# A graph layer on one core: TensorE waits once a chunk for the last of VectorE's sums, in place of four waits for its parts

## The chip, the cores and the metric

The kernel runs on one core of a Trainium2 chip. The time is that of the device for one launch, in microseconds (us); lower is better. It takes one launch and no arithmetic on the host.

## The reference

```python
h = jnp.maximum(_layernorm(x, axis=-1), 0.0)          # x: 8192 x 256, float32
a = adj.astype(x.dtype)                               # adj: 8192 x 8192, int32 of 0 and 1
deg = jnp.sum(a, axis=1, keepdims=True)
x1 = a @ h / deg
out = x + jnp.concatenate([x1, h], axis=1) @ weight + bias   # weight: 512 x 256
```

Nearly all of the arithmetic is the product of the 8192 x 8192 adjacency matrix with a matrix of 256 columns.

## The kernel before, in words

**Setup.** The kernel first makes the right-hand side: layer norm and relu of x, the products with the two halves of the weight, and from the first of these the right-hand combinations of a Strassen-like scheme, which stay in SBUF as `forms` (seven right-hand matrices B11, T1, B22, B21, T3, T2, T4, each as a high and a low fp16 part side by side, 256 columns, with a column of ones more where the row sums `deg` are wanted, hence 257). The second of these products is added to x and kept in the output in DRAM.

**The large product.** `adj` is gone through in NP = 32 row pairs p, each in CHUNKS = 4 chunks c. A chunk is numbered n = 4p + c. For each chunk three engines work one behind the other:

- POOL (GpSimd) starts the transfers of `adj` into `stage` (three slots; `load_next`, which issues at L308 four DMAs a half pair). The second half of the next pair is asked for when VectorE has transposed chunk c = 1 (`blocks_ready`); behind it in POOL's order stands `combine` (L207 to L214), which adds up the seven finished products of the pair before.
- VectorE (DVE) makes the seven left-hand matrices of the chunk in `ring`, which has two buffers, b = c % 2. In this order: `blocks` with m = 0 (L667, a transpose that gives A11 and A12, signal `first_ready`); `blocks` with m = 1 (L671, a transpose that gives A21 and A22, signal `blocks_ready`); `left_sum` 0 (L679, S1, signal `s1_ready`); `left_sum` 1 (L683, S2 and S3, signal `s23_ready`); `left_sum` 2 (L687, S4, signal `s4_ready`). L667 overwrites A11 and A12 once TensorE has done with those of chunk n - 2 (`used_a`); L671 waits until TensorE has done with all of chunk n - 2 (`used_b`). Ahead of chunk c = 3 VectorE runs `finish` of the pair before (L707 to L714), which waits for POOL's `combine`.
- TensorE (PE) runs in each chunk seven products of eight matmuls (all at L950), each matmul with a weight load (PEld) of its own that is issued while the matmul before it runs. Their order in the loop is A11·B11 and A12·B21 (into `acc_a`), S1·T1 (`acc_b`), A22·T4 and S2·T2 (`acc_a`), S3·T3 (`acc_b`), S4·B22 (`acc_c`). So S4, the last thing that VectorE makes, is also the last that TensorE reads.

Each of these engines keeps its own program order; the semaphores alone tie them. In `chunk`, TensorE waits at four places for VectorE:

```python
pe.wait_ge(first_ready, n + 1)     # ahead of A11 and A12
pe.wait_ge(s1_ready, n + 1)        # ahead of S1
pe.wait_ge(s23_ready, n + 1)       # ahead of S2
pe.wait_ge(s4_ready, n + 1)        # ahead of S4
```

`free(i)` waits in a pair's first chunk for ScalarE's evacuation of the accumulators. TensorE's pairs 0 and 1 are written out, with p a Python integer; pairs 2 to 30 are a loop (`with pe.Fori(2, NP - 1) as p`), where p is a register; pair 31 is written out again, its last two chunks in another order of products (`last_chunks`). POOL's loop covers pairs 2 to 28, and its pairs 29 to 31 are written out.

Of the kernel before, what the change touches and what calls it, by code (L numbers as in the profile page):

```python
# [5 lines left out]
def graph_layer_kernel(nc: bass.Bass, x: bass.AP, adj: bass.AP, weight: bass.AP, bias: bass.AP, out: bass.AP):  # L6
# [60 lines left out]
    with ctx:  # L67
# [6 lines left out]
        def sem(name):  # L74
            return ctx.enter_context(nc.semaphore(name))
# [92 lines left out]
        first_ready = sem("first_ready")  # L168
        blocks_ready = sem("blocks_ready")
        s1_ready = sem("s1_ready")  # L170
        s23_ready = sem("s23_ready")
        s4_ready = sem("s4_ready")
# [17 lines left out]
        def rest(j):  # L190

            return j + 1 if j < LATE[0] else max(LATE[0], j + 1 - (LATE[1] - LATE[0]))

        def after(eng, s, v):

            if not isinstance(v, int) or v > 0:
                eng.wait_ge(s, v)
# [705 lines left out]
        def _(pe):  # L903
# [40 lines left out]
            def product(c, left, right, to, fresh):  # L944

                y, w0, b = c // 2, CW * (c % 2), c % 2
                width = 257 if to in (M5, M3) else 256
                for w in range(CW):
                    for e in range(2):
                        last = nc.tensor.matmul(acc[to], ring_e[:, b, left, w, :, e],  # L950
                                                forms[:, 2 * (8 * y + w0 + w) + e, right, 0:width],
                                                start=(fresh and c == 0 and w == 0 and e == 0),
                                                stop=(c == CHUNKS - 1 and w == CW - 1 and e == 1),
                                                skip_group_check=True)
                return last

            def chunk(p, c):

                n = p * CHUNKS + c
                first, end = c == 0, c == CHUNKS - 1  # L960
                final = isinstance(p, int) and p == NP - 1

                def free(i):
                    if first:
                        after(pe, evac, p * 5 + (i - 5))

                def done(ins):
                    if end:
                        ins.then_inc(acc_done, 1)

                if isinstance(p, int) and p == 0:
                    pe.wait_ge(form_ready, 8 * c + 8)
                    pe.wait_ge(form_rest, rest(8 * c + 7))
                pe.wait_ge(first_ready, n + 1)
                free(1)
                product(c, A11, B11, M1, True)
                product(c, A12, B21, M2, False).then_inc(used_a, 1)
                if isinstance(p, int) and p == 0:
                    pe.wait_ge(blocks_ready, n + 1)
                    product(c, A22, T4, M4, True)  # L980
                if isinstance(p, int) and p == 0 and first:
                    pe.wait_ge(g_out, NQ)
                    pe.wait_ge(z_done, NQ)
                pe.wait_ge(s1_ready, n + 1)
                free(2)
                done(product(c, S1, T1, M5, True))
                free(3)
                if not isinstance(p, int) or p > 0:
                    product(c, A22, T4, M4_LAST if final else M4, True)
                pe.wait_ge(s23_ready, n + 1)  # L990
                done(product(c, S2, T2, M6, final))
                free(4)
                done(product(c, S3, T3, M7, True))
                pe.wait_ge(s4_ready, n + 1)
                free(5)
                product(c, S4, B22, M3, True).then_inc(used_b, 1)

# [53 lines left out]
            for c in range(CHUNKS):  # L1051
                chunk(0, c)
            for c in range(CHUNKS):
                chunk(1, c)
            with pe.Fori(2, NP - 1) as p:
                for c in range(CHUNKS):
                    chunk(p, c)
# [27 lines left out]
```

## Time and profile before

| | us |
|---|---|
| median of 3 runs | 900.82 |
| lowest and highest | 900.18, 901.47 |
| the profiled execution's own time | 901.22 |
| its span in the profile | 899.5 |

TensorE is busy in 99% of the span, VectorE in 90%, POOL in 53%, ScalarE in 19%; the granted TensorE clock is 1.00 over the span. In the page, the busy time of a matmul is counted to its modelled end, so that successive matmuls overlap: the distance of two starts tells how long one takes, not its mean duration. In a timeline, a row's first number is the start of the first of the instructions that are merged in it, the second the time to the end of the last.

### The profile page before, as it was taken

What the parts mean: (1) busy time and instruction counts of PE and PEld (TensorE: products, weight loads), DVE (VectorE), ACT (ScalarE), POOL (GpSimd) and SP (SyncE); (2) the same over time, 40 slices, a digit from 0 to 9 for tenths busy, and PEclk for the clock granted to TensorE, in tenths of its full rate; (3) what the DMA queues carried; (4) which work ended last, traced back from release to release, by engine and by line L of the source; (5) the groups of instructions that cost most, each with busy time, mean ns of one, the idle gap of its engine ahead of it and who ended that gap; (6) DMA issues with size and microseconds to landing.
All of it is one profiled execution on the core that took longest, in us unless ns stands there. A gap on an engine that the chain in (4) does not pass through costs nothing.

```text
span 899.5 us, 21060 instructions
## 1 busy us (share of the span) xinstructions
PE 891.9 (99%) x8102; PEld 792.5 (88%) x8102; DVE 807.8 (90%) x1060; ACT 173.7 (19%) x334; POOL 477.5 (53%) x607
## 2 busy tenths in 40 slices
PE   8999999999999999999999999999999999999998
PEld 6899988888888888888888888888888888888887
DVE  7999999888898898898889888889898888889997
ACT  6999810011111111100011111111100011111110
POOL 3799964455545444555454554454454545554431
PEclk9999999999999999999999999999999999999999
DMA  8964789999999999999999999999999999999941
GB/s 231 243 170 127 161 176 213 219 221 213 206 190 196 198 194 195 191 191 182 198 193 202 195 190 192 178 196 198 194 193 189 190 194 197 198 191 193 187 85 36
DMA packets 93848, 168.78 MB, mean 188 GB/s; under 512 B 10496, under 2 KB 12288, under 8 KB 93824
## 3 DMA queue, kind: packets, MB, share of 16 engines
q0 software_dynamic: 69632, 134.23, 82.2%
q1 hardware_dynamic: 23312, 33.58, 13.1%
q10 hardware_dynamic: 880, 0.66, 0.2%
q8 instruction: 14, 0.23, 0.1%
q14 instruction: 10, 0.08, 0.0%
HBM read 285.87 MB, written 16.78 MB: 336 GB/s over the span
## 4 chain that ended last, share of the span: by engine, by line
PE 84%; DVE 12%; DMA 2%; issue 1%; ACT 1%; POOL 0%; SPq 0%; POOLq 0%
PE acc_a L950 47%; PE acc_b L950 24%; PE acc_c L950 12%; DVE forms L621 3%; DVE ring L608 2%; DVE stage L615 2%; DVE acc_c L587 2%; DMA stage<-in_adj_dram 1%; PE acc_b L1022 1%; DVE ring L667 1%; DVE ring L671 1%; PE p_max L950 0%; DVE ring L679 0%; DMA out_dram<-stage 0%; ACT ring L384 0%
## 5 line engine op out<-in xcount | busy, mean ns | idle before, releaser
L950 PE MATMUL acc_a<-forms,ring 128*128 128x256 f16 x4064 | 484.7, 272 | 0.3 <-DVE ring L683 0.3
L950 PEld LDWEIGHTS acc_a<-forms,ring 128*128 128x128 f16 x4064 | 396.3, 98 | 48.6 <-DVE ring L683 0.6
L308 POOL DMA_DIRECT2D stage<-in_adj_dram x256 | 148.9, 584 | 232.9 <-DVE ring L671 210.6
L950 PE MATMUL acc_b<-forms,ring 128*128 128x257 f16 (+1 forms) x2048 | 266.2, 273 | 0.1
L950 PEld LDWEIGHTS acc_b<-forms,ring 128*128 128x128 f16 x2048 | 199.9, 98 | 24.8 <-DVE ring L679 0.6
L671 DVE STREAM_TRANSPOSE ring<-stage 128x1024 uint32<-128x1024 uint32 x128 | 155.9, 1218 | 36.5 <-PE acc_c L950 36.2
L464 ACT ACTIVATE work<-acc_a 128x512 f32<-128x512 f32 x64 | 38.1, 596 | 665.3 <-PE acc_a L950 665.3
L683 DVE TENSOR_TENSOR ring<-ring 128x2048 f16<-128x2048 f16 x128 | 158.8, 1241 | 4.3
L667 DVE STREAM_TRANSPOSE ring<-stage 128x1024 uint32<-128x1024 uint32 x128 | 158.4, 1237 | 1.5 <-DMA stage<-in_adj_dram 1.5
L950 PE MATMUL acc_c<-forms,ring 128*128 128x257 f16 x1024 | 133.7, 273 | 0.0
L323 POOL TENSOR_TENSOR work<-work,biasb 128x512 f32<-128x512 f32 x32 | 42.7, 1333 | 138.3 <-DMA work<-out_dram 138.3
L687 DVE TENSOR_TENSOR ring<-ring 128x1024 f16<-128x1024 f16 x128 | 108.3, 846 | 4.4
L950 PEld LDWEIGHTS acc_c<-forms,ring 128*128 128x128 f16 x1024 | 99.4, 97 | 13.2
L679 DVE TENSOR_TENSOR ring<-ring 128x1024 f16<-128x1024 f16 x128 | 93.4, 730 | 4.3
L207 POOL TENSOR_TENSOR work<-work 128x896 f32<-128x896 f32 x31 | 65.4, 2109 | 5.1 <-ACT work L464 4.8
L212 POOL TENSOR_TENSOR work<-work 128x256 f32<-128x256 f32 x31 | 40.8, 1316 | 2.4
L384 ACT ACTIVATE ring<-stage,work 128x256 f32<-128x256 f32 x64 | 34.8, 592 | 3.8 <-DVE work L564 3.7
L922 PE MATMUL acc_a<-ring 128*128 128x256 f16 x256 | 33.0, 273 | 0.7 <-DVE stage L615 0.5
L922 PE MATMUL acc_b<-ring 128*128 128x256 f16 x256 | 33.4, 273 | 0.1
L302 POOL TENSOR_TENSOR work<-work 128x256 f32<-128x256 f32 x32 | 24.8, 776 | 15.7 <-ACT work L403 15.6
L714 DVE SCALAR_TENSOR_TENSOR work<-work,rdeg 128x256 f32<-128x256 f32 x62 | 27.4, 483 | 4.0
L410 ACT ACTIVATE forms<-work 128x896 f16<-128x896 f32 x32 | 30.3, 947 | 2.8 <-POOL work L305 2.7
(84 smaller groups left out, 543.9 us busy)
## 6 DMA issues: line engine op xcount, KB each, us to landing
stage<-in_adj_dram POOLq DMA_DIRECT2D x256, 512.0 KB, 9.0
out_dram<-stage SPq DMA_DIRECT2D x64, 128.0 KB, 2.3
work<-out_dram SPq DMA_DIRECT2D x128, 64.0 KB, 3.1
out_dram<-work SPq DMA_DIRECT2D x124, 64.0 KB, 1.7
stage<-in_x_dram SPq DMA_DIRECT2D x60, 128.0 KB, 3.2
stage<-in_x_dram ACTq DMA_DIRECT2D x4, 64.0 KB, 3.0
stage<-in_x_dram SPq DMA_DIRECT2D x4, 64.0 KB, 2.9
ring<-in_L_gnn_weight_dram SPq DMA_DIRECT2D x2, 128.0 KB, 3.3
```

The costliest lines, as they stand in the source:

```text
L207: step(1, eng.tensor_tensor(pc[:, :, 0:H], pc[:, :, 0:H], pc[:, :, H:2 * H], ALU.add))
L212: step(5, eng.tensor_tensor(cb[:, 1:4:2], cb[:, 4:6], pc[:, M5:M5 + 1, 0:H].broadcast_to([P, 2, H]), ALU.subtract))
L308: pool.dma_start(stage[K * q:K * q + K, slot], adj_v[p, y, q]).then_inc(staged[slot], 16)
L323: pool.tensor_tensor(zt[:, :, :], zt[:, :, :], biasb[:, :].rearrange("p (a f) -> p a f", a=1).broadcast_to([P, 2, FO]), ALU.add)\
L464: nc.scalar.activation(dst, src, ACT.Copy).then_inc(evac, 1)
L667: nc.vector.transpose(ring_u[:, b, A11:A12 + 1], stage_u[:, slot, 0, :, :, w:w + CW])\
L671: nc.vector.transpose(ring_u[:, b, A21:A22 + 1], stage_u[:, slot, 1, :, :, w:w + CW])\
L679: nc.vector.tensor_tensor(ring[:, b, S1], ring[:, b, A21], ring[:, b, A22], ALU.add)\
L683: nc.vector.tensor_tensor(ring[:, b, S3:S2 + 1:S2 - S3], ring[:, b, A11:S1 + 1:S1 - A11], ring[:, b, A21:A11 + 1:A11 - A21], ALU.subtract) ...
L687: nc.vector.tensor_tensor(ring[:, b, S4], ring[:, b, A12], ring[:, b, S2], ALU.subtract)\
L922: nc.tensor.matmul(out[:, u], hT[:, j % 2, a, u, c, :], wparts[:, 0, c, cols], start=(u == 0 and c == 0 and a == 0), stop=False, skip_grou ...
L950: last = nc.tensor.matmul(acc[to], ring_e[:, b, left, w, :, e], forms[:, 2 * (8 * y + w0 + w) + e, right, 0:width], start=(fresh and c == ...
```

## The change

Where p is a register (pairs 2 to 30), TensorE waits once, at the head of the chunk, for `s4_ready`, and the waits for `first_ready`, `s1_ready`, `s23_ready` and the later one for `s4_ready` are gone. VectorE signals the four in this order, so the last includes the other three. Pairs 0, 1 and 31 keep their waits.

```diff
                     if end:
                         ins.then_inc(acc_done, 1)
 
+                whole = not isinstance(p, int)
+                if whole:
+                    pe.wait_ge(s4_ready, n + 1)
                 if isinstance(p, int) and p == 0:
                     pe.wait_ge(form_ready, 8 * c + 8)
                     pe.wait_ge(form_rest, rest(8 * c + 7))
-                pe.wait_ge(first_ready, n + 1)
+                if not whole:
+                    pe.wait_ge(first_ready, n + 1)
                 free(1)
                 product(c, A11, B11, M1, True)
                 product(c, A12, B21, M2, False).then_inc(used_a, 1)
@@ -981,17 +985,20 @@
-                pe.wait_ge(s1_ready, n + 1)
+                if not whole:
+                    pe.wait_ge(s1_ready, n + 1)
                 free(2)
                 done(product(c, S1, T1, M5, True))
                 free(3)
                 if not isinstance(p, int) or p > 0:
                     product(c, A22, T4, M4_LAST if final else M4, True)
-                pe.wait_ge(s23_ready, n + 1)
+                if not whole:
+                    pe.wait_ge(s23_ready, n + 1)
                 done(product(c, S2, T2, M6, final))
                 free(4)
                 done(product(c, S3, T3, M7, True))
-                pe.wait_ge(s4_ready, n + 1)
+                if not whole:
+                    pe.wait_ge(s4_ready, n + 1)
                 free(5)
                 product(c, S4, B22, M3, True).then_inc(used_b, 1)
```

On TensorE, in the body of the loop, one chunk (c = 1, and alike c = 2 and 3) before. Two rows of `acc_a` with a wait are A11 and S2, the one of `acc_b` is S1, the one of `acc_c` is S4:

```order
-L974 REGISTER_ALU
-L950 MATMUL acc_a<-forms,ring 128x256 [waits first_ready]
-L950 MATMUL acc_a<-forms,ring 128x256 x15
-L950 MATMUL acc_b<-forms,ring 128x257 [waits s1_ready]
-L950 MATMUL acc_b<-forms,ring 128x257 x7
-L950 MATMUL acc_a<-forms,ring 128x256 x8
-L950 MATMUL acc_a<-forms,ring 128x256 [waits s23_ready]
-L950 MATMUL acc_a<-forms,ring 128x256 x7
-L950 MATMUL acc_b<-forms,ring 128x256 x8
-L950 MATMUL acc_c<-forms,ring 128x257 [waits s4_ready]
-L950 MATMUL acc_c<-forms,ring 128x257 x7
```

The same chunk with the change:

```order
+L973 REGISTER_ALU
+L950 MATMUL acc_a<-forms,ring 128x256 [waits s4_ready]
+L950 MATMUL acc_a<-forms,ring 128x256 x15
+L950 MATMUL acc_b<-forms,ring 128x257 x8
+L950 MATMUL acc_a<-forms,ring 128x256 x16
+L950 MATMUL acc_b<-forms,ring 128x256 x8
+L950 MATMUL acc_c<-forms,ring 128x257 x8
```

The wait for `s4_ready` has moved ahead by the 48 matmuls of six products; the matmuls themselves and their order are as they were. On VectorE, ScalarE, POOL and SP no instruction and no wait is moved.

## Rows read from the trace of the kernel before

**Rows 1.** The page: busy time of each engine, and its largest group.
```profile
PE 891.9 (99%) x8102; PEld 792.5 (88%) x8102; DVE 807.8 (90%) x1060; ACT 173.7 (19%) x334; POOL 477.5 (53%) x607
...
L950 PE MATMUL acc_a<-forms,ring 128*128 128x256 f16 x4064 | 484.7, 272 | 0.3 <-DVE ring L683 0.3
```

**Rows 2.** Timeline of PE, 405 to 432 us: pair 12, chunk starts; columns start, us, instruction.
```profile
405.50 1.91 PE L950 MATMUL acc_a<-forms,ring 128*128 128x256 f16 x16
407.25 1.05 PE L950 MATMUL acc_b<-forms,ring 128*128 128x257 f16 x8
...
411.64 1.91 PE L950 MATMUL acc_a<-forms,ring 128*128 128x256 f16 x16
...
423.90 1.91 PE L950 MATMUL acc_a<-forms,ring 128*128 128x256 f16 x16
...
430.03 1.91 PE L950 MATMUL acc_a<-forms,ring 128*128 128x256 f16 x16
```

**Rows 3.** Timeline of DVE, 405 to 430 us, pair 12; in brackets idle before, releaser.
```profile
405.70 1.25 DVE L671 STREAM_TRANSPOSE ring<-stage 128x1024 uint32<-128x1024 uint32 x1 [0.77 <-PE acc_c L950]
...
408.97 0.69 DVE L687 TENSOR_TENSOR ring<-ring 128x1024 f16<-128x1024 f16 x1
...
416.88 0.23 DVE L707 TENSOR_SCALAR rdeg<-deg,dscale 128x2 f32<-128x2 f32 x1 [0.58 <-POOL work L214]
...
422.62 0.69 DVE L687 TENSOR_TENSOR ring<-ring 128x1024 f16<-128x1024 f16 x1
...
427.91 0.69 DVE L687 TENSOR_TENSOR ring<-ring 128x1024 f16<-128x1024 f16 x1
```

**Rows 4.** Timeline of POOL, 405 to 430 us, pair 12.
```profile
407.60 2.36 POOL L308 DMA_DIRECT2D stage<-in_adj_dram  x4 [2.87 <-DVE ring L671]
409.97 2.11 POOL L207 TENSOR_TENSOR work<-work 128x896 f32<-128x896 f32 x1
```

**Rows 5.** Timeline of PE, 160 to 182 us: pair 2, chunks 0 and 3.
```profile
160.25 1.91 PE L950 MATMUL acc_a<-forms,ring 128*128 128x256 f16 x16
...
178.64 1.91 PE L950 MATMUL acc_a<-forms,ring 128*128 128x256 f16 x16
```

**Rows 6.** Timeline of DVE, 160 to 210 us: S4 of pairs 2 and 3.
```profile
162.08 0.69 DVE L687 TENSOR_TENSOR ring<-ring 128x1024 f16<-128x1024 f16 x1
...
181.05 0.69 DVE L687 TENSOR_TENSOR ring<-ring 128x1024 f16<-128x1024 f16 x1
...
204.67 0.69 DVE L687 TENSOR_TENSOR ring<-ring 128x1024 f16<-128x1024 f16 x1
```

**Rows 7.** Timelines of DVE and PEld, 155 to 156.1 us: a wait that ends late.
```profile
155.10 0.69 DVE L679 TENSOR_TENSOR ring<-ring 128x1024 f16<-128x1024 f16 x1
...
155.84 0.34 PEld L950 LDWEIGHTS acc_b<-forms,ring 128*128 128x128 f16 x4 [0.21 <-DVE ring L679]
```

**Rows 8.** Timelines of POOL, 258 to 265 and 577 to 585 us: pairs 6 and 19.
```profile
262.01 2.37 POOL L308 DMA_DIRECT2D stage<-in_adj_dram  x4 [3.32 <-issue]
...
580.61 2.37 POOL L308 DMA_DIRECT2D stage<-in_adj_dram  x4 [4.20 <-issue]
```

**Rows 9.** Timelines of DVE and PE, 590 to 600 us: pair 19, chunk 3.
```profile
595.59 0.69 DVE L687 TENSOR_TENSOR ring<-ring 128x1024 f16<-128x1024 f16 x1
...
595.59 1.91 PE L950 MATMUL acc_a<-forms,ring 128*128 128x256 f16 x16
```

**Rows 10.** Timeline of DVE, 822 to 855 us: S4 of chunk 1, pairs 29 and 30.
```profile
825.92 3.26 DVE L687 TENSOR_TENSOR ring<-ring 128x1024 f16<-128x1024 f16 x1
...
850.45 3.26 DVE L687 TENSOR_TENSOR ring<-ring 128x1024 f16<-128x1024 f16 x1
```

**Rows 11.** Timelines of POOL and PE, 822 to 832 us: pair 29.
```profile
826.51 2.11 POOL L207 TENSOR_TENSOR work<-work 128x896 f32<-128x896 f32 x1
...
828.59 1.91 PE L950 MATMUL acc_a<-forms,ring 128*128 128x256 f16 x16
```

**Rows 12.** Timeline of PE, 0 to 12 us: the first matmuls of the program.
```profile
2.51 5.30 PE L1022 MATMUL acc_b<-work 128*128 128x256 f16 x24 [2.51 <-POOL forms L289]
```

## The prediction

> **What bounds the kernel now.** I read the page first. TensorE is busy 99% of the span, and its largest group, the 4064 matmuls into `acc_a`, sat idle for 0.3 us in all ahead of them [rows 1]. So in the loop TensorE never waits, and the time is the number of matmuls times the distance between their starts. VectorE is busy 90%, so it is the engine that comes next, with little to spare.
>
> The timelines of a pair tell how much. I took pair 12 for the loop's settled part. TensorE's chunks start at 405.50, 411.64, 423.90 (chunk 3) and 430.03 (the next pair's chunk 0) [rows 2]: a pair takes 430.03 - 405.50 = 24.53 us and a chunk 6.13. VectorE ends S4 of chunk 1 at 408.97 + 0.69 = 409.66, that is 1.98 us before TensorE starts that chunk; S4 of chunk 3 at 423.31, 0.59 before; S4 of the next chunk 0 at 428.60, 1.43 before [rows 2, 3]. This lead over the **start** of the chunk is what decides the change. Before, S4 was needed only behind 48 matmuls, 48 x 0.109 = 5.25 us later.
>
> What sets the lead: L671 of a chunk starts 0.20 us after TensorE has left the chunk two before (405.70 against 405.50), and L707 of `finish` waits for POOL's sums (416.88, 0.58 idle) [rows 2, 3]. Both are tied to TensorE's own pace, so in the settled part the leads repeat from pair to pair. What breaks the pattern is found by taking, for each of the 116 chunks of the loop, the end of L687 against the start of the chunk. There are three places, below.
>
> **What the change removes.** Three waits a chunk, 348 in the loop. Sixteen matmuls with no wait among them take 407.25 - 405.50 = 1.75 us, 0.1094 each; a pair's 224 take 24.53, 0.1095 each [rows 2]. At 0.1094 the pair would be 24.51, so its waits together cost 0.02 us by these rows, 0.7 us over 29 pairs; with the rows' rounding of 0.01 us in 1.75 it may be 0.16 us a pair, 4.6 us in all. I take 0: weight loads are issued while the matmul before them runs and the waits hang on them, and TensorE's queue shows no gap at them. Both ends stay for the range, the nearer one with more weight.
>
> **What it adds.** The wait at the chunk's head. Where S4 ends after the chunk's scheduled start, TensorE stands still by that lateness plus the time from signal to start. A wait that did end late tells the latter: L679 ends at 155.79, the weight load behind it starts at 155.84 [rows 7], so 0.05; with rounding I take 0.06. Behind the waiting instruction on TensorE stands everything, ScalarE's evacuations wait for it later, and VectorE's L671 of the chunk after next too; a stall therefore shifts the whole rest of the program once, and gives VectorE the same time as lead, up to the settled leads, where VectorE waits for TensorE again.
>
> 1. *Pair 2, the loop's first.* VectorE comes out of setup behind TensorE. S4 of chunk 0 ends at 162.77, the chunk starts at 160.25: 2.52 late. S4 of chunk 3 ends at 181.74, the chunk starts at 178.64: 3.10 late [rows 5, 6]. VectorE isn't waiting for TensorE there, so a stall of 2.58 at chunk 0 doesn't delay chunk 3's S4, and there 0.58 more are paid: together 3.10 + 0.06 = **3.16 us**. The lateness isn't paid again: from chunk 3 of pair 2 to that of pair 3 VectorE takes 204.67 - 181.05 = 23.62 us [rows 6], less than TensorE's 24.53, so without the stall it would catch up 0.91 a pair, and with 3.16 gained it is at the settled lead from pair 3 on.
> 2. *Pairs 6 and 19.* POOL issues the four DMAs at 580.61, with "issue" as what ended the idle time [rows 8]; in pair 12 they started 407.60 - 405.50 = 2.10 after the pair's start [rows 2, 4], and pair 19's start is 595.59 - 3 x 6.13 = 577.20 [rows 9], so here it is 3.41: 1.3 late. `combine` stands behind them, `finish` waits for it, and S4 of chunk 3 ends at 596.28, 0.69 after the chunk's start at 595.59 [rows 9]. Cost 0.69 + 0.06 = 0.75. Pair 6 has the same late issue (262.01, "issue") [rows 8]. VectorE is there still catching up; once the stall of pair 2 has settled it, its lateness would be that of pair 19. 2 x 0.75 = **1.50 us**. That it comes again in the same pairs I take from the two being of one size; none or four of them are the bounds, 0 and 3.0.
> 3. *Pairs 29 and 30.* Here POOL's program is written out, and its L207 starts at 826.51, while L687 of chunk 1 (from 825.92) is under way; L687 takes 3.26 in place of 0.69 and ends at 829.18, against a chunk start at 828.59 [rows 10, 11]: 0.59 late. In pair 12 L207 started at 409.97, after L687 had ended at 409.66 [rows 3, 4]. Pair 30 shows the 3.26 again at 850.45 [rows 10], 24.53 later, against a start 24.53 later. Cost 2 x (0.59 + 0.06) = **1.30 us**. What holds VectorE is over when POOL's operation is (826.51 + 2.11 = 828.62).
>
> The Trainium skill, page "SBUF — State Buffer", section "SBUF: two separate sides", says that VectorE and GpSimd share a port pair as an exclusive lock, which a VectorE operation with two SBUF inputs wants too when GpSimd reads SBUF, and that the loser blocks for the whole instruction. The trace agrees (3.26 in place of 0.69). By that rule the collision depends on the order of VectorE and POOL alone, which the change leaves, and the 1.30 stay in the sum; were it chance, they would go and the sum be 4.66.
>
> **The sum.** 3.16 + 1.50 + 1.30 - 0 = 5.96 us. Against the profiled execution's own time: 901.22 + 5.96 = 907.2; that execution stands 0.4 above the median of the runs, 900.82, so against the median **906.8 us**, 0.7% more. Nothing is late next: chunk 3's lead of 0.59 is the smallest of the settled ones, and a stall adds to it.
>
> **The rivals.**
>
> *A. The waits themselves cost time* (faster). Place: the 348 removed waits. Price: at most 4.6 us by the rounding above. It decides the sign where the stalls come to less than that, that is if a wait costs over 5.96 / 348 = 17 ns, or if VectorE's lateness in pair 2 is mostly gone. Against it: 4.6 / 348 is 13 ns, and 0.02 us a pair is what the rows show at face value. With the pair 2 stall gone it gives 900.82 + 2.8 - 4.6 = 899.0.
>
> *B. No change.* The lateness at pair 2 belongs to this execution only, and the rest too. Against: the runs before agree within 1.3 us, but they would do so with any VectorE lead, since part-wise waits hide it. Time 900.8 to 902.
>
> *C. TensorE's clock falls in the stall of pair 2.* The first 24 matmuls of the program, after an idle stretch of 2.51 us, take 5.30 us, 0.221 each [rows 12], against 0.109 in the loop: the 1.2 GHz level against 2.4. The stall of 2.58 would be TensorE's longest idle stretch since. If as many matmuls were slow again, 24 x 0.112 = 2.7 us are lost, of which 0.58 lie where TensorE would wait for chunk 3 anyway: + 2.1, 908.9. Against: the program's start followed a longer rest than the profile shows, and TensorE is busy all but without a break ahead of pair 2 (99% of the span) [rows 1].
> The Trainium skill, page "TensorE: Matmul & The Clock Gate", section "HAM oscillation — how this bites in real kernels", warns that a matmul stream broken by long idle gaps finds its clock halved behind each. By it the sum would be C's, 908.9.
>
> *D. The collision of 3. comes in every pair.* L207 starts only 0.31 us after L687's end in pair 12. If the new wait moved the two against each other, each of the 29 pairs would pay 0.65, 27 x 0.65 = 17.6 more: 924.4. Against: both are released by VectorE's L671, not by TensorE.
>
> **How the numbers follow.** My forecast 0.70 (904 to 908); A 0.02; B 0.06; C 0.12; D and other repeated stalls 0.10. The range, 904.6 to 909.3, takes in the forecast with POOL's late issues left out (905.3) or doubled (908.3), part of the waits' cost, and C; B, D and A are left out. A difference under about 0.2% (1.8 us) can't be told from none in this kernel. Faster by more than that: A, 0.02. Within: B, 0.06. Slower: the rest, 0.92.
>
> **What would show it.** In the new profile: matmuls of `acc_a` with some 6 us idle before them, released by VectorE's L687 (its line as before); one gap of about 2.6 us near 160 us and one of about 0.6 at chunk 3 of the same pair; then none until pair 6, one of 0.75 there and in pair 19, two of 0.65 in chunk 1 of pairs 29 and 30. Chunk starts 24.53 apart in between, and the granted clock at 1.00. It is wrong if gaps stand in every pair (D), if matmuls behind the first gap start 0.22 apart (C), or if a pair takes less than 24.5 (A).

## The result, and the profile after

The changed kernel takes 906.15 us (median of 6 runs, 905.31 to 908.61), the kernel before 900.70 beside it: ratio 1.0064, 95% interval 1.0049 to 1.0079. It is slower by 5.45 us; 906.8 had been forecast. The profiled execution took 908.61, and it is one of the two out of six whose mean granted clock was 0.998; the four at 1.000 took 905.31 to 906.24. One execution of a kernel of the experiments ran in a slower state (1032.52 us at a mean clock of 0.852, with 24 matmuls added ahead of pair 2), and it is left out of every comparison.

The page of the changed kernel, engines and largest group, as [rows 1] before:

```profile
PE 893.8 (99%) x8102; PEld 792.5 (87%) x8102; DVE 814.6 (90%) x1060; ACT 173.4 (19%) x334; POOL 474.7 (52%) x607
...
L950 PE MATMUL acc_a<-forms,ring 128*128 128x256 f16 x4064 | 485.9, 273 | 4.9 <-DVE ring L687 4.6
```

The group that had 0.3 us of idle time ahead of it has 4.9, and 4.6 of them end with VectorE's L687, the maker of S4. TensorE now waits where it never had. The waits of this group for L687, in all, with their count and the longest:

```profile
PE acc_a L950 <- DVE ring L687: 4.6, 5, 2.4
```

Five places, and the timelines of TensorE show them. Pair 2, where [rows 5] had chunk starts at 160.25 and 178.64:

```profile
159.46 1.04 PE L950 MATMUL acc_c<-forms,ring 128*128 128x257 f16 x8
162.95 3.06 PE L950 MATMUL acc_a<-forms,ring 128*128 128x256 f16 x16 [2.44 <-DVE ring L687]
165.80 1.62 PE L950 MATMUL acc_b<-forms,ring 128*128 128x257 f16 x8
...
170.75 1.91 PE L950 MATMUL acc_a<-forms,ring 128*128 128x256 f16 x16
...
189.15 1.91 PE L950 MATMUL acc_a<-forms,ring 128*128 128x256 f16 x16
```

The idle time in brackets counts from the modelled end of the last matmul. What a stall costs is read from the starts: eight matmuls of `acc_c` take 0.88, so chunk 0 was due at 159.46 + 0.88 = 160.34 and came at 162.95, **2.61** late. From there the chunk takes 170.75 - 162.95 = 7.80 in place of 6.13, **1.67** more. Its first 16 matmuls take 165.80 - 162.95 = 2.85 in place of 1.75, which is 1.10 of it; the other 0.57 lie in the eight of `acc_b` behind them. The next three chunks take 189.15 - 170.75 = 18.40, three times 6.13, without a stall at chunk 3. The stretches of this pair show the clock; the columns are the stretch, its length, busy time (count) of PE, PEld, DVE, ACT, POOL, the granted clock, DMA share and GB/s:

```profile
150.00:160.20 10.20, 10.20 (x95) 9.05 (x94) 9.96 (x14) 1.96 (x4) 2.30 (x4) 1.00 1.12 227
162.90:163.50 0.60, 0.55 (x5) 0.51 (x6) 0.60 (x1) 0.00 (x0) 0.00 (x0) 1.00 1.12 205
163.50:166.90 3.40, 3.40 (x19) 2.40 (x17) 3.33 (x4) 0.00 (x0) 2.19 (x3) 0.51 1.12 211
167.00:190.00 23.00, 23.00 (x212) 20.50 (x211) 20.40 (x23) 2.35 (x5) 9.64 (x13) 1.00 1.12 221
```

TensorE went on at full clock behind the stall, fell to 0.51 from 163.50 to 166.90, the 1.2 GHz level, and rose again.

The other four stalls, at chunk 3 of pairs 6 and 19 and chunk 1 of pairs 29 and 30 [rows 8 to 11]:

```profile
280.24 1.04 PE L950 MATMUL acc_c<-forms,ring 128*128 128x257 f16 x8
281.88 1.92 PE L950 MATMUL acc_a<-forms,ring 128*128 128x256 f16 x16 [0.59 <-DVE ring L687]
...
599.84 1.04 PE L950 MATMUL acc_c<-forms,ring 128*128 128x257 f16 x8
601.47 1.71 PE L950 MATMUL acc_a<-forms,ring 128*128 128x256 f16 x14 [0.58 <-DVE ring L687]
...
835.32 1.92 PE L950 MATMUL acc_a<-forms,ring 128*128 128x256 f16 x16 [0.47 <-DVE ring L687]
860.49 1.71 PE L950 MATMUL acc_a<-forms,ring 128*128 128x256 f16 x14 [0.48 <-DVE ring L687]
```

Pair 6 costs 281.88 - 281.12 = 0.76, pair 19 601.47 - 600.72 = 0.75; with the same 0.17 between idle time and cost, pairs 29 and 30 cost 0.64 and 0.65. Between them nothing is lost: pair 12 in the changed kernel starts at 410.65 and pair 13 at 435.17, 24.52 apart, against 24.53 in [rows 2], though its twelve waits that are gone were all met before.

```profile
410.65 1.91 PE L950 MATMUL acc_a<-forms,ring 128*128 128x256 f16 x16
...
435.17 1.91 PE L950 MATMUL acc_a<-forms,ring 128*128 128x256 f16 x16
```

One pause more is too short to be marked as idle; it stands at chunk 3 of pair 20:

```profile
625.12 1.04 PE L950 MATMUL acc_c<-forms,ring 128*128 128x257 f16 x8
626.20 1.92 PE L950 MATMUL acc_a<-forms,ring 128*128 128x256 f16 x16
```

626.20 - 626.00 = 0.20. It is a wait for S4 too, whose sum L687 ends at 626.14; the second trace of the changed kernel, below, has no such pause. The ledger of this execution: 2.61 + 1.67 + 0.76 + 0.75 + 0.20 + 0.64 + 0.65 = 7.28, and 0.09 by which pair 2 was due later than before (160.34 against 160.25), 7.37; the two profiled executions differ by 908.61 - 901.22 = 7.39.

### The profile page after: what moved, and what is told of

Its sections match the earlier page's. It is cut to its first block, busy times and chain, and to the rows that moved or that the text cites. A ratio compares the mean times of both kernels' runs of the same rounds, so it can differ in the third digit from the quotient of the medians.

```text
span 906.9 us, 21031 instructions
## 1 busy us (share of the span) xinstructions
PE 893.8 (99%) x8102; PEld 792.5 (87%) x8102; DVE 814.6 (90%) x1060; ACT 173.4 (19%) x334; POOL 474.7 (52%) x607
## 4 chain that ended last, share of the span: by engine, by line
PE 76%; DVE 16%; DMA 2%; issue 2%; POOL 2%; ACT 1%; SPq 0%; POOLq 0%; DVEq 0%
PE acc_a L950 43%; PE acc_b L950 22%; PE acc_c L950 11%; DVE forms L621 3%; DVE ring L608 2%; DVE stage L615 2%; DVE acc_c L587 2%; DVE ring L671 2%; DMA stage<-in_adj_dram 1%; DVE ring L683 1%; DVE ring L667 1%; DVE ring L687 1%; DVE ring L679 1%; DMA ring<-in_L_gnn_weight_dram 1%; POOL work L207 0%
## 5 line engine op out<-in xcount | busy, mean ns | idle before, releaser
L667 DVE STREAM_TRANSPOSE ring<-stage 128x1024 uint32<-128x1024 uint32 x128 | 158.3, 1237 | 1.1 <-DMA stage<-in_adj_dram 1.1
L687 DVE TENSOR_TENSOR ring<-ring 128x1024 f16<-128x1024 f16 x128 | 115.2, 900 | 4.4
L679 DVE TENSOR_TENSOR ring<-ring 128x1024 f16<-128x1024 f16 x128 | 92.5, 722 | 4.3
L207 POOL TENSOR_TENSOR work<-work 128x896 f32<-128x896 f32 x31 | 65.2, 2105 | 5.8 <-ACT work L464 5.5
L212 POOL TENSOR_TENSOR work<-work 128x256 f32<-128x256 f32 x31 | 42.9, 1382 | 2.4
L302 POOL TENSOR_TENSOR work<-work 128x256 f32<-128x256 f32 x32 | 24.8, 775 | 16.2 <-ACT work L403 16.1
```

Of the source, the lines that this page charges most:

```text
L207: step(1, eng.tensor_tensor(pc[:, :, 0:H], pc[:, :, 0:H], pc[:, :, H:2 * H], ALU.add))
L212: step(5, eng.tensor_tensor(cb[:, 1:4:2], cb[:, 4:6], pc[:, M5:M5 + 1, 0:H].broadcast_to([P, 2, H]), ALU.subtract))
L667: nc.vector.transpose(ring_u[:, b, A11:A12 + 1], stage_u[:, slot, 0, :, :, w:w + CW])\
L679: nc.vector.tensor_tensor(ring[:, b, S1], ring[:, b, A21], ring[:, b, A22], ALU.add)\
L687: nc.vector.tensor_tensor(ring[:, b, S4], ring[:, b, A12], ring[:, b, S2], ALU.subtract)\
```

## Experiments

Each kernel ran in rounds beside the kernel before. Over it means over the median of the kernel before in the same group (900.52, 900.55 and 900.75 us).

### The changed kernel once more, in an execution at full clock

> The changed kernel once more, beside the kernels of this group. One theory, the ledger: 5.96 us over before (3.16 in pair 2, 2 x 0.75 in pairs 6 and 19, 2 x 0.65 in pairs 29 and 30), ratio about 1.0066, and in executions whose mean granted clock is under 1.000 about 1.1 us more (16 matmuls at the 1.2 GHz level lose 1.67, of which 0.58 would be waited anyway). The rival, that the clock makes all of the spread of the first six runs: 2 us more in those executions.

905.88 us, ratio 1.0060 (1.0047 to 1.0073), 5.4 over. All five executions had a mean clock of 0.999 or 1.000. Its TensorE in pair 2:

```profile
159.06 1.04 PE L950 MATMUL acc_c<-forms,ring 128*128 128x257 f16 x8
161.63 1.92 PE L950 MATMUL acc_a<-forms,ring 128*128 128x256 f16 x16 [1.52 <-DVE ring L687]
...
179.15 1.04 PE L950 MATMUL acc_c<-forms,ring 128*128 128x257 f16 x8
180.62 1.92 PE L950 MATMUL acc_a<-forms,ring 128*128 128x256 f16 x16 [0.42 <-DVE ring L687]
```

Two stalls, as forecast, but 161.63 - 159.94 = 1.69 and 180.62 - 180.03 = 0.59, together 2.28 and not 3.16. The reason stands 28 us earlier. The kernel before, timeline of VectorE at the start of pair 1:

```profile
133.50 1.25 DVE L667 STREAM_TRANSPOSE ring<-stage 128x1024 uint32<-128x1024 uint32 x1 [1.48 <-DMA stage<-in_adj_dram]
```

This execution of the changed kernel, the same place:

```profile
131.40 0.69 DVE L687 TENSOR_TENSOR ring<-ring 128x1024 f16<-128x1024 f16 x1
132.23 1.25 DVE L667 STREAM_TRANSPOSE ring<-stage 128x1024 uint32<-128x1024 uint32 x1
```

VectorE waits there for the first half of pair 1 of `adj`, 1.48 in one execution and next to nothing in another, and has no spare time to make it good before pair 2: from the start of that L667 to the end of pair 2's first S4 it takes 29.27 in the kernel before and 29.26 here. The part-wise waits hid that; the single wait pays it.

Inside these 29.3 us lies something that the prediction didn't see. The kernel before, VectorE's S4 of chunk 1 of pair 1, and POOL's sum beside it:

```profile
142.89 3.26 DVE L687 TENSOR_TENSOR ring<-ring 128x1024 f16<-128x1024 f16 x1
...
143.49 2.11 POOL L207 TENSOR_TENSOR work<-work 128x896 f32<-128x896 f32 x1
```

It is the collision of pairs 29 and 30 [rows 10, 11] once more, in a pair that POOL has written out too, 3.26 in place of 0.69. Up to 2.57 us of VectorE's lateness in pair 2 (2.52 at chunk 0 and 3.10 at chunk 3) can thus come from it and not from setup. It is less if POOL's sums, kept out of its way, would come later; no run takes this one away, so its share is not shown.

### Fewer pairs with the whole wait

Parts in pairs 2 to 8, the whole from pair 9 on. `chunk` has the choice as an argument in this kernel (not printed):

```diff
-            with pe.Fori(2, NP - 1) as p:
+            with pe.Fori(2, 9) as p:
                 for c in range(CHUNKS):
                     chunk(p, c)
+            with pe.Fori(9, NP - 1) as p:
+                for c in range(CHUNKS):
+                    chunk(p, c, True)
```

> TensorE's loop is cut in two: pairs 2 to 8 wait for the parts as before, pairs 9 to 30 once for the whole. Theory, the ledger: VectorE has caught up by pair 9, so the 3.16 of pair 2 and the 0.75 of pair 6 aren't paid; left are 0.75 to 0.95 in pair 19 and the one behind it, and 2 x 0.65 in pairs 29 and 30: 2.05 to 2.25 us over before, ratio 1.0023 to 1.0025, clock 1.000. Rival, a cost in every pair of the whole wait: 22 of 29 pairs keep it, so over 4 us.

902.66 us (11 runs, 902.21 to 903.23), ratio 1.0024 (1.0015 to 1.0034), 2.1 over. Its trace has three stalls with 1.5 us of idle time, in pairs 19, 29 and 30, and none elsewhere:

```profile
PE acc_a L950 <- DVE ring L687: 1.5, 3, 0.6
```

Three times 0.17 more make 2.0. So 22 pairs with the whole wait cost what three of them show, and rival D, a cost in every pair, falls.

The whole in pair 2 alone:

```diff
+            for c in range(CHUNKS):
+                chunk(2, c, True)
-            with pe.Fori(2, NP - 1) as p:
+            with pe.Fori(3, NP - 1) as p:
```

> Only pair 2 waits for the whole, pairs 3 to 30 for the parts. Theory: 3.16 us over before, ratio 1.0035 (1.1 us more where the clock falls), idle stretches of 2.60 at chunk 0 and 0.58 at chunk 3 of pair 2 and none behind. Rival, that the lateness is paid again later: over 5 us.

903.01 us, ratio 1.0031 (1.0020 to 1.0041), 2.5 over; seven of eight executions 902.74 to 903.45, the eighth at clock 0.998 took 905.41. The trace has two stalls and none behind them:

```profile
161.46 1.93 PE L950 MATMUL acc_a<-forms,ring 128*128 128x256 f16 x16 [1.47 <-DVE ring L687]
...
180.47 1.92 PE L950 MATMUL acc_a<-forms,ring 128*128 128x256 f16 x16 [0.44 <-DVE ring L687]
```

1.47 + 0.44 of idle time and 0.17 for each make 2.25. The lateness is paid once. The 3.16 lie inside the interval (1.8 to 3.7 us) but above what this trace shows; they were the size of one execution. The two edits add up: 2.1 + 2.5 is 4.6, and with pair 6's 0.75, which neither has, 5.35, against the changed kernel's own 5.4.

### Which signal is waited for

```diff
                 if whole:
-                    pe.wait_ge(s4_ready, n + 1)
+                    pe.wait_ge(s23_ready, n + 1)
...
-                if not whole:
-                    pe.wait_ge(s4_ready, n + 1)
+                pe.wait_ge(s4_ready, n + 1)
                 free(5)
```

> Two waits a chunk in the loop: for S2 and S3 at the head, for S4 in its old place ahead of its product. Theory: the price is the lateness of the last signal that is waited for at the head. S2 and S3 of pair 2 end 1.80 late in chunk 0 (162.05 against 160.25) and 2.38 in chunk 3 (181.02 against 178.64), so 2.44 there; in pair 19 they end with the chunk's start, so 0.05; in pairs 29 and 30 ahead of it, 0. Sum 2.5 us over before, ratio 1.0028. Rival, that any wait at the head costs what the whole one does: 5.4 to 6 us.

902.46 us (11 runs), ratio 1.0023 (1.0014 to 1.0032), 1.9 over; the profiled execution 903.13, 2.6 over. In the loop, its TensorE was idle at the head for more than 0.1 in pair 2 alone:

```profile
161.60 1.92 PE L950 MATMUL acc_a<-forms,ring 128*128 128x256 f16 x16 [1.78 <-DVE ring L683]
...
180.47 1.92 PE L950 MATMUL acc_a<-forms,ring 128*128 128x256 f16 x16 [0.31 <-DVE ring L683]
```

The stalls of pairs 6, 19, 29 and 30 are gone, since S2 and S3 are in time there and S4 is waited for only where it is used. In pair 2 the rows give 2.4 (2.09 of idle time and twice 0.17), near the 2.5 expected; the 1.9 of the medians is less, within its interval (1.3 to 2.9). The price follows the lateness of the last signal at the head, not the fact of a wait at the head.

### What a wait costs that is met

```diff
+                def again():
+                    if not isinstance(p, int):
+                        pe.wait_ge(first_ready, n + 1)
...
+                again()
                 product(c, A12, B21, M2, False).then_inc(used_a, 1)
...
+                again()
                 if not isinstance(p, int) or p > 0:
                     product(c, A22, T4, M4_LAST if final else M4, True)
...
                 free(4)
+                again()
                 done(product(c, S3, T3, M7, True))
```

> The kernel before with three more waits a chunk in the loop, 348 in all, on a signal that has long been given. Theory, a met wait costs TensorE nothing: the same time as before, a pair 24.53. Rival, a met wait costs issue time of up to 13 ns: up to 4.6 us more, a pair up to 24.69.

900.60 us (11 runs) against 900.55, ratio 0.9999 (0.9990 to 1.0009). The 348 more waits cost 0.05 us, and at the interval's end 0.8, 2.3 ns each. All 348 stand in its trace, 290 on weight loads and 58 as instructions of their own. Chunks of it start at 405.12 and 411.25, 6.13 apart as before:

```profile
405.12 1.91 PE L950 MATMUL acc_a<-forms,ring 128*128 128x256 f16 x16
...
411.25 1.91 PE L950 MATMUL acc_a<-forms,ring 128*128 128x256 f16 x16
```

Rival A falls: there was nothing to gain by removing waits, as the changed kernel's own pair of 24.52 tells too.

### The collision in pairs 29 and 30

```diff
                     load_next(p + 1, 1, r + 1)
+                    if isinstance(p, int) and p >= 29:
+                        pool.wait_ge(s4_ready, p * CHUNKS + 2)
                     combine(pool, p - 1)
```

> In pairs 29 to 31 POOL waits ahead of its sums until VectorE has made S4 of chunk 1, so the two operations can't overlap. Theory, the port collision: L687 of chunk 1 takes 0.69 there in place of 3.26, the stalls of 2 x 0.65 in pairs 29 and 30 are gone, 1.3 us less than the changed kernel of this group. Rival, that L687 is slow in these pairs for another cause (the end of POOL's loop, the last transfers): it still takes 3.26 and the time is the changed kernel's.

905.50 us (5 runs), ratio 1.0056 (1.0043 to 1.0069): the time alone, 0.4 under the changed kernel's with intervals that overlap, doesn't tell. Nor do the profiled executions alone, 904.60 against 906.04, since 0.31 of that are there by pair 19 (its stalled chunk starts at 598.79 against 599.10). The trace does. VectorE, S4 of chunk 1 in pairs 29 and 30 (L689 is the line of L687 here), where [rows 10] had 3.26:

```profile
829.13 0.69 DVE L689 TENSOR_TENSOR ring<-ring 128x1024 f16<-128x1024 f16 x1
...
853.66 0.69 DVE L689 TENSOR_TENSOR ring<-ring 128x1024 f16<-128x1024 f16 x1
```

and TensorE has no idle time there. The same edit on top of parts up to pair 8:

> Two edits together: parts up to pair 8 and the whole from pair 9, and POOL's sums in pairs 29 to 31 held until S4 of chunk 1. If the items of the ledger add up, the 2 x 0.65 go from the 2.1 us that the first edit had left: 0.75 us over before (ratio 1.0008), one idle stretch, in pair 19, and none in pairs 29 and 30. Rival, that removing one stall lets another lateness show: over 1.2 us.

901.84 us (11 runs), ratio 1.0014 (1.0005 to 1.0023), 1.1 over, where the kernel without the second edit was 2.1 over. That is 1.0 less; 1.3 had been expected, and the intervals overlap. The profiled execution took 903.59; about 2.0 of that are a longer setup (a matmul of pair 0 starts at 121.94, the same one at 119.98 in the kernel without the second edit). One wait for S4 is left, in pair 19:

```profile
PE acc_a L952 <- DVE ring L689: 0.6, 1, 0.6
```

The other way round, the changed kernel with POOL's pairs 2 to 4 written out too:

```diff
             pair(1, 1)
-            with pool.Fori(1, 10) as t:
+            for p in range(2, 5):
+                pair(p, p)
+            with pool.Fori(2, 10) as t:
```

> The changed kernel with POOL's pairs 2 to 4 written out too and its loop from pair 5 on; transfers and sums are the same and in the same order. Two questions. First, the collision: theory, it comes from written-out code, since POOL then starts its four transfers 0.30 after VectorE's L671 and not 0.65, and L207 meets L687 of chunk 1; so L687 of chunk 1 takes 3.26 in pairs 3 and 4 (and perhaps 2), each such pair stalls TensorE by 0.65, and the time is 1.3 to 2.0 us over the changed kernel's. Rival, the collisions of pairs 29 and 30 come from the end of the program: none here, the same time. Second, the late issue: if it is counted from the start of POOL's loop, it moves three pairs later, to pairs 9 and 22; if from the start of the program or by transfers, it stays in 6 and 19.

909.41 us, ratio 1.0093 (1.0079 to 1.0108). VectorE, S4 of chunk 1 in pairs 2 and 3:

```profile
167.12 3.26 DVE L689 TENSOR_TENSOR ring<-ring 128x1024 f16<-128x1024 f16 x1
...
192.62 3.25 DVE L689 TENSOR_TENSOR ring<-ring 128x1024 f16<-128x1024 f16 x1
```

POOL's sum in the same kernel, pair 3:

```profile
193.21 2.10 POOL L207 TENSOR_TENSOR work<-work 128x896 f32<-128x896 f32 x1
```

and two new stalls, in pairs 3 and 4:

```profile
195.93 1.92 PE L952 MATMUL acc_a<-forms,ring 128*128 128x256 f16 x16 [0.48 <-DVE ring L689]
...
221.11 1.92 PE L952 MATMUL acc_a<-forms,ring 128*128 128x256 f16 x16 [0.48 <-DVE ring L689]
```

The collision can be taken away and put where one likes; it comes from POOL's written-out pairs, whose sum begins just behind the start of L687. Two stalls are 1.3 us of the 3.3 by which this kernel is further over before than the changed one (8.7 against 5.4). The rest lies in pair 2, which collides as well. In the profiled execution this doesn't show as a stall, as the clock fell there: chunk 0 was due at 160.51 and came at 162.95, and the chunk then took 7.81, so that chunk 1 started at 170.76, behind the end of its S4 at 170.38. At full clock it would have been due at 169.08, and TensorE would have stood still for 1.36 more. That puts pair 2 at 170.44 - 166.64 = 3.8 against the 2.28 of the second trace of the changed kernel, 1.5 more, of which some is this execution's own later first S4 (2.44 behind the chunk's due start against 1.69). It is an estimate from these rows; the trace of an execution at full clock wasn't taken (three of the five had 0.999 or 1.000).

### The late issue in pairs 6 and 19

Four more transfers in setup, so that any count of POOL's transfers is shifted by one group (the real first load comes later in setup):

```diff
-            load(0, 0, 0)
+            for q in range(Q):
+                pool.dma_start(stage[K * q:K * q + K, 0], adj_v[0, 0, q]).then_inc(extra, 16)
...
+                if s == 12:
+                    pool.wait_ge(extra, 16 * Q)
+                    load(0, 0, 0)
```

> Four more transfers of POOL's queue during setup (each part of the first half pair twice). Theory, the late issue is tied to the count of POOL's transfers, since 52 of them, 13 groups of four, lie between two late ones (pairs 6, 12, 19, 25, in turn in the first and the second group of a pair): it comes one group earlier, in the second group of pairs 5 and 18, where it is hidden, and in the first of pairs 12 and 25, so the stalls of 0.75 stand in pairs 12 and 25 and not in 6 and 19. The time is the same as the changed kernel's. Rival, tied to the time or to the loop: they stay in pairs 6 and 19. Second rival, chance: anywhere.

908.24 us, ratio 1.0095 (1.0082 to 1.0108), and the stalls stay in pairs 6 and 19:

```profile
163.84 1.92 PE L955 MATMUL acc_a<-forms,ring 128*128 128x256 f16 x16 [2.34 <-DVE ring L692]
182.83 1.92 PE L955 MATMUL acc_a<-forms,ring 128*128 128x256 f16 x16 [0.42 <-DVE ring L692]
...
281.69 1.92 PE L955 MATMUL acc_a<-forms,ring 128*128 128x256 f16 x16 [0.58 <-DVE ring L692]
```

My theory of a count of transfers fell, at least of one that four more would shift by a group. Nor did the issue move when POOL's loop began three pairs later (the kernel of the section above has its stalls in pairs 6 and 19 too), so it isn't counted from the loop's start. The kernel with a longer idle stretch, below, issues that group at 270.84, 8.8 us after the 262.01 of [rows 8], in pair 6 again: not tied to the time. It belongs to these pairs in every trace; what holds POOL there stays open. The extra 2.4 us of this kernel lie ahead of pair 6: pair 2 lost 2.34 + 0.42 + 0.34 = 3.1 here, 0.8 more than in the first experiment, and setup was longer.

### The clock

24 matmuls of constant operands ahead of pair 2, into an accumulator that nothing reads then:

```diff
+            for i in range(24):
+                nc.tensor.matmul(p_max[:, 0:256], forms[:, 0, B11, 0:P], forms[:, 0, B11, 0:256], start=True, stop=True)
+            for c in range(CHUNKS):
+                chunk(2, c, True)
-            with pe.Fori(2, NP - 1) as p:
+            with pe.Fori(3, NP - 1) as p:
...
```

> 24 matmuls of constant operands into an accumulator that nothing reads stand ahead of pair 2, in the time in which TensorE would wait. If the idle stretch of pair 2 is what makes the clock fall, the clock is 1.000 in every execution, there is no idle stretch of over 1 us, and the time is that of the changed kernel at full clock, 5.4 to 6.0 us over before. If the clock falls for another reason, one execution in three or so still shows it under 1.000. 24 x 0.109 = 2.62 us of work against a stall of 2.60, so the filling costs at most 0.1 us.

Ratio 1.0065 (1.0052 to 1.0078), the profiled execution 905.72, 5.2 over. The stall is filled:

```profile
159.28 2.78 PE L1062 MATMUL p_max<-forms 128*128 128x256 f16 x24
161.89 1.91 PE L950 MATMUL acc_a<-forms,ring 128*128 128x256 f16 x16
```

None of the five executions that are compared had a clock under 1.000. But the unfilled kernel of the same group had none under 0.999 either, so this alone doesn't tell. Hence the pair with a longer stretch, TensorE held until S4 of chunk 1 is there:

```diff
+            pe.wait_ge(s4_ready, 2 * CHUNKS + 2)
             for c in range(CHUNKS):
                 chunk(2, c, True)
...
```

> Ahead of pair 2 TensorE waits for S4 of chunk 1, not only of chunk 0. The idle stretch becomes 7.75 (167.94 + 0.06 against 160.25), and VectorE has its settled lead behind it, so chunk 3 isn't waited for: 7.75 + 1.5 + 1.3 = 10.6 us over before at full clock. Theory, that the clock falls in a long enough idle stretch: it is under 1.000 in every execution, some 16 matmuls take 0.213, which lose 1.67, and now nothing covers it: 12.2 us over before. Rival, that the clock isn't tied to the stretch: 10.6, and under 1.000 only now and then.

912.40 us, ratio 1.0127 (1.0111 to 1.0142), 11.7 over; the clock was 0.996 in all four executions. TensorE:

```profile
159.07 1.04 PE L950 MATMUL acc_c<-forms,ring 128*128 128x257 f16 x8
166.50 3.59 PE L950 MATMUL acc_a<-forms,ring 128*128 128x256 f16 x16 [6.38 <-DVE ring L687]
...
175.44 1.91 PE L950 MATMUL acc_a<-forms,ring 128*128 128x256 f16 x16
```

and the stretch behind the pause, with the clock in the third column from the right:

```profile
166.50:172.30 5.80, 5.80 (x28) 4.10 (x29) 1.25 (x1) 0.00 (x0) 5.34 (x7) 0.50 1.13 213
```

The chunk takes 175.44 - 166.50 = 8.94 in place of 6.13: 2.81 lost to the 1.2 GHz level. The same stretch filled with 72 matmuls:

> The same wait for S4 of chunk 1, with 72 matmuls of constant operands ahead of it (72 x 0.109 = 7.85 us). Theory: no idle stretch, clock 1.000 in every execution, 10.6 to 10.8 us over before; the difference to the kernel with the empty stretch is what the clock costs, 1.6 us. Rival: no difference.

911.56 us, ratio 1.0124 (1.0109 to 1.0140), 10.8 over; the clock was 1.000 in all four.

```profile
159.79 8.02 PE L1062 MATMUL p_max<-forms 128*128 128x256 f16 x72
167.65 1.91 PE L950 MATMUL acc_a<-forms,ring 128*128 128x256 f16 x16
```

In the medians the filling is worth 0.8, not 1.6, and the intervals overlap; the traces explain the size. The empty stretch lost 6.55 (166.50 - 159.95) and 2.81 to the clock, 9.36; the filled one 7.86 (167.65 - 159.79), since 72 matmuls were more than was to be filled. The difference is 1.5 by these rows, and the two profiled executions, 913.15 and 911.47, are 1.7 apart. That an idle stretch is what brings the clock down is shown for this length: four of four with it, none of four without. For the shorter stalls of pair 2 the executions of all kernels tell: where TensorE stands idle at the head of that pair, 1.47 to 2.44 us in the profiled executions (six kernels), 8 of 45 had a mean clock of 0.998; where it doesn't (five kernels, with parts in pair 2 or with matmuls in the gap), none of the 42 compared had less than 0.999. Which of the short stalls bring it down stays open.

## Why the prediction was right, and where a size was off

- **The bound.** That TensorE never waited in the loop and that VectorE's lead over the chunk's start decides held: each stall ends with L687, and a settled pair still takes 24.5.
- **Met waits cost nothing.** Held, 0.05 us for 348.
- **Pair 2, 3.16.** The mechanism held (two stalls, the second 0.59 where 0.58 was forecast, paid once). The size was off: it measured 2.28 and 2.25 in two executions and 3.1 in another. The step that failed is the one that took the lateness of one execution for that of all; the wait of 1.48 for a transfer at the start of pair 1 was in the trace of before, and the prediction left it out. This 0.9 alone puts the sum at 5.1, against 5.4 measured. "VectorE comes out of setup behind TensorE" was only part of the cause as well: the collision in pair 1 lies between.
- **Pairs 6 and 19, 0.75 each.** Measured 0.76 and 0.75, in these pairs in every trace of the changed kernel. The trust that they would come again was right, without a cause known; the one that a later experiment gave them was wrong, so this term is in part luck. In the first trace a pause of 0.20 in pair 20 came on top, which the sum hadn't.
- **Pairs 29 and 30, 0.65 each.** Measured 0.64 and 0.65; a wait of POOL's takes them away, and written-out pairs bring more. The list of such places was one short: pair 1 has the collision too. The lock of the port pair that the Trainium skill states ("SBUF — State Buffer", section "SBUF: two separate sides") agrees with L687's 3.24 to 3.26 under L207 and 0.69 where the two don't meet. By the rows L687 starts 0.59 ahead of L207 and is yet the one that is held [rows 10, 11], so the order of the starts in the profile doesn't tell who is held; its times on POOL are rough.
- **Rival C, the clock.** Given 0.12; it came in two of the first six executions of the changed kernel and none of the next five, and over all six kernels that stall there in 8 of 45. Where it came, the time is 2.0 over the others in the ledger (2.61 + 1.67 against 1.69 + 0.59), close to the 2.1 forecast, but made otherwise: 1.1 from the slow matmuls less what they cover, 0.9 from a longer stall. The slow matmuls lost 1.67, not 2.7: fewer ran slow than at the program's start. The Trainium skill's warning ("TensorE: Matmul & The Clock Gate", section "HAM oscillation — how this bites in real kernels") agrees with the four of four executions of the 6.55 stretch.
- **Rivals A, B, D.** Met waits cost nothing (A), the stalls of pairs 2, 6, 19, 29 and 30 came in both traces of the changed kernel (B), and 22 pairs cost three stalls (D).
- **The sum.** 5.96 against 5.45 in the medians. It came this near partly because errors offset each other: pair 2 was 0.9 too large at full clock, while the pause in pair 20 and the clock's falls, in two of six, were not in it.

## What to carry to other kernels

A wait moved ahead costs nothing in the settled part if the signal leads there, and everything in the places where it doesn't: start of the loop, single iterations in which another engine is late, code written out at the end. So take the lead of the signal over the new place in every iteration, not in one, and look where its largest value comes from; if that is a wait for a transfer it will differ from run to run. Waits that are always met cost TensorE nothing that could be measured here (348 of them 0.05 us) and are slack worth keeping: they let a producer be late by part of a chunk.

## What was not expected of the hardware

- From signal to start it isn't one number. At chunk 3, where the wait hangs on the weight load, L687's end at 179.87 + 0.69 = 180.56 is followed by TensorE at 180.62, 0.06 later; at the loop's head, where it hangs on a register instruction (29 of these in the trace, one a pair), L687's end at 162.12 + 0.69 = 162.81 is followed at 162.95, 0.14 later. In the kernel with the whole wait in pair 2 alone, where that pair is written out and has no such instruction, chunk 0 starts 0.06 behind the signal too (160.71 + 0.69 = 161.40, then 161.46). In the changed kernel's profiled execution, the row for the latter:

```profile
162.12 0.69 DVE L687 TENSOR_TENSOR ring<-ring 128x1024 f16<-128x1024 f16 x1
```

  in the second trace of the changed kernel, the row for the former:

```profile
179.87 0.69 DVE L687 TENSOR_TENSOR ring<-ring 128x1024 f16<-128x1024 f16 x1
```

- Idle stretches of much the same length did not all bring the clock down: 2.44 and 2.27 of idle time did, 2.34 in the kernel with four more transfers did not, nor did 1.52.
- When the clock fell behind the stall of 2.61, it stayed at 1.00 for the first matmuls, and fell only at 163.50, with TensorE at work again.
